# An eleventh table picked by matmul for the last four tiles, and a reordered end, in a recommendation tower

## The edit

Table 4 (1,250 rows, ten chunks of 128) becomes an eleventh picked table, for units 6 and 7 (tiles 12 to 15) alone; in the other units it is gathered as before. Table 2 stays gathered in unit 0. The gathered rows of a tile are divided among five banks so that the last one has one row or two.

The picked features lie in three buffers of six features each, two for a unit, where there were two buffers of ten. The raw tables land in half of eT, in the third buffer and in zT.

The third layer, one output row over 256 samples, is computed in four column groups of TensorE, 64 samples in each; its result is four rows on four partitions. In the last tile one result of the first layer moves ahead of the last transposes, and the next two move behind the second and behind the last run of dots.

```diff
-PICKED_ROWS = {..., 26: 1000, 1: 1250, 2: 1250}
+PICKED_ROWS = {..., 26: 1000, 1: 1250, 2: 1250, 4: 1250}
-LAST_IN = range(1, UNITS)
+SOME_UNITS = {2: range(1, UNITS), 4: (6, 7)}
...
-        pickedT = sb("pickedT", [128, 2, NP, UNIT])
+        pickedT = sb("pickedT", [128, 3, FIRST_HALF, UNIT])
...
+            sp.wait_ge(lo_split, max(k for k in range(NP) if k % RAW == RAW - 1) + 1)
             for part in range(1, PARTS):
                 r = PART_ROWS[part]
                 sp.dma_start(zT[r:128, part, :], zeros_in[0:128 - r, :]).then_inc(weights_loaded, 16)
...
-                    terms = [(w3s[:, c:c + 1], h2[:, c, 0:n]) for c in range(H2C)]
-                to = bank[0:128 if m < MLP - 1 else 1, 0:n]
+                    each = n // GROUPS
+                    for c in range(H2C):
+                        pe.wait_ge(layer_copied, MLP * trip + H1C + c + 1)
+                        for g in range(GROUPS):
+                            op = nc.tensor.matmul(bank[g * GROUP:g * GROUP + 1, 0:each], w3s[:, c:c + 1],
+                                                  h2[:, c, g * each:(g + 1) * each], start=c == 0, stop=c == H2C - 1,
+                                                  tile_position=(0, g * GROUP))
+                    op.then_inc(layer_filled, 1)
+                    return
...
             dense_layer(WHOLE, 0)
+            dense_layer(WHOLE, 1)
             turn_rows(n + 1, 3)
             turn_rows(n + 1, 4)
-            dense_layer(WHOLE, 1)
             dot_products(n + 1, 0)
+            dot_products(n + 1, 1)
             dense_layer(WHOLE, 2)
-            dot_products(n + 1, 1)
             dot_products(n + 1, 2)
+            dot_products(n + 1, 3)
             dense_layer(WHOLE, 3)
-            dot_products(n + 1, 3)
             dense_layer(WHOLE, 4)
             dense_layer(WHOLE, 5)
             turn_pairs(n + 1)
```

More of the change, by code:

```diff
@@ L10 @@
 HALF = GROUP // 2
-PICKED_ROWS = {5: 1000, 11: 1000, 15: 1000, 17: 1000, 18: 1000, 24: 1000, 25: 1000, 26: 1000, 1: 1250, 2: 1250}
+PICKED_ROWS = {5: 1000, 11: 1000, 15: 1000, 17: 1000, 18: 1000, 24: 1000, 25: 1000, 26: 1000, 1: 1250, 2: 1250, 4: 1250}
 PICKED = list(PICKED_ROWS)
-LAST_IN = range(1, UNITS)
+SOME_UNITS = {2: range(1, UNITS), 4: (6, 7)}
 GATHERED = [f for f in range(FEATURES) if f not in PICKED]
@@ L23, with picked_in @@
 ALL = sum(CHUNKS)
-PICKS = [(u, k) for u in range(UNITS) for k in range(NP) if k < NP - 1 or u in LAST_IN]
+def picked_in(u):
+    return sum(1 for f in PICKED if u in SOME_UNITS.get(f, range(UNITS)))
+PICKS = [(u, k) for u in range(UNITS) for k in range(picked_in(u))]
+FIRST_HALF = 6
 BUNCHES = 2
@@ L33 @@
 RAW = 4
-SLOTS = 10
-SKIPPED = 5
+SLOTS = 11
+SKIPPED = (6, 5)
 RUNS = 4
 RUN = HALF * 2 // RUNS
-SLOTS_BEFORE_LAST_RUN = 6
+SLOTS_BEFORE_LAST_RUN = 7
 def bunches_in(n):
@@ L49, in bunches_in @@
     mine = both // 2 if n % UNIT_TILES else both - both // 2
-    return tuple(int(slot != SKIPPED or mine == SLOTS) for slot in range(SLOTS))
+    return tuple(int(slot not in SKIPPED[:SLOTS - mine]) for slot in range(SLOTS))
 SHIFTS = (FEATURES - 1) // 2
@@ L64, with bank_with @@
 PER_BANK = 4
-NB = -(-(NG + 1) // PER_BANK)
+ROWS = NG + NP - picked_in(0)
+NB = -(-ROWS // PER_BANK)
 def gathered_in(n):
-    return GATHERED if n // UNIT_TILES in LAST_IN else GATHERED + PICKED[-1:]
+    return ORDER[:NG + NP - picked_in(n // UNIT_TILES)]
 def bank_of(n, j):
-    return j * PER_BANK, min(PER_BANK, len(gathered_in(n)) - j * PER_BANK)
+    count = len(gathered_in(n))
+    ends = [min(b * PER_BANK, count - (NB - b)) for b in range(NB)] + [count]
+    return ends[j], ends[j + 1] - ends[j]
+def bank_with(n, a):
+    return max(j for j in range(NB) if bank_of(n, j)[0] <= a)
 def gathers_until(n, j):
@@ L145, in build @@
         ids_of = sb("ids_of", [128, ID_SLOTS, UNIT], I32)
-        rows = sb("rows", [128, 2, NG + 1, DIM])
+        rows = sb("rows", [128, 2, ROWS, DIM])
         hi = sb("hi", [128, ALL * DIM], F32R)
@@ L161, in build @@
         h2 = sb("h2", [128, H2C, UNIT])
-        ys = sb("ys", [1, 2, UNIT])
+        ys = sb("ys", [128, 2, UNIT // GROUPS])
         turned = pb("turned")
@@ L187, in build @@
         y_stored = [sem(f"y_stored{k}") for k in range(2)]
-        raw_halves = [pickedT[:, 1, :, :].rearrange("p f b -> p (f b)"), eT[:, 1, :, :].rearrange("p b f -> p (b f)")]
+        eT_1, size = eT[:, 1, :, :].rearrange("p b f -> p (b f)"), max(CHUNKS) * DIM
+        raw = [eT_1[:, 0:size], eT_1[:, size:2 * size], pickedT[:, 2, :, :].rearrange("p f b -> p (f b)"),
+               zT[:, :, :].rearrange("p a b -> p (a b)")]
         def raw_of(k):
-            half, at = raw_halves[k % RAW // 2], k % 2 * max(CHUNKS) * DIM
-            return half[:, at:at + CHUNKS[k] * DIM]
+            return raw[k % RAW][:, 0:CHUNKS[k] * DIM]
         def chunks_of(k):
@@ L222, in pairs_bank @@
             return layer[RESULTS.index(("pairs", n)) % 2] if n < TILES - 3 else numbers
-        all_tables = tables | {PICKED[-1]: picked_tables[-1].rearrange("p (c d) -> (p c) d", d=DIM)}
+        all_tables = tables | {f: picked_tables[PICKED.index(f)].rearrange("p (c d) -> (p c) d", d=DIM) for f in SOME_UNITS}
         block = ctx.enter_context(nc.Block())
@@ L233, in _ @@
                 for a, f in enumerate(gathered_in(n)):
-                    if n >= 2 and a % PER_BANK == 0:
-                        pool.wait_ge(turned_filled, NB * (n - 2) + a // PER_BANK + 1)
+                    if n >= 2 and any(a == bank_of(m, j)[0] for m in (n - 2, n) for j in range(NB)):
+                        pool.wait_ge(turned_filled, NB * (n - 2) + max(bank_with(n - 2, a), bank_with(n, a)) + 1)
                     pool.indirect_dma_start(
@@ L238, in _ @@
                         bass.IndirectOffsetOnAxis(ap=index[:, n, f:f + 1].bitcast(U32), axis=0),
-                    ).then_inc(gathered[n % 2][a // PER_BANK], 16)
+                    ).then_inc(gathered[n % 2][bank_with(n, a)], 16)
         @block.sync
@@ L265, in store_y @@
                 sp.wait_ge(layer_copied, MLP * (trip + 1))
-                sp.dma_start(out[t0 * TILE:t1 * TILE, :].rearrange("b o -> o b"),
-                             ys[:, trip % 2, 0:(t1 - t0) * TILE]).then_inc(y_stored[trip % 2], 16)
+                sp.dma_start(out[t0 * TILE:t1 * TILE, :].rearrange("(g b) o -> g (b o)", g=GROUPS),
+                             ys[0:128:GROUP, trip % 2, 0:(t1 - t0) * TILE // GROUPS]).then_inc(y_stored[trip % 2], 16)
             sp.dma_start(index[:, 0, :], by_tile[:, 0, :]).then_inc(index_loaded[0], 16)
@@ L333, in copy_picks, with place_picked @@
                     if i % BUNCHES == BUNCHES - 1:
+                        half = int(k >= FIRST_HALF)
+                        third, at = (2 * u + half) % 3, (NP if half else FIRST_HALF) - 1 - k
+                        if u == 1 and k == 0:
+                            act.wait_ge(lo_split, NP)
                         if u >= 2 and k == 0:
                             act.wait_ge(picked_placed, 2 * UNIT_TILES * (u - 1))
+                        if u >= 1 and k == FIRST_HALF:
+                            act.wait_ge(picked_placed, 2 * UNIT_TILES * u - 1)
                         act.wait_ge(onehot_used, i + 1)
-                        nc.scalar.copy(pickedT[:, u % 2, NP - 1 - k, :], pick[i // BUNCHES % 2][:, 0:UNIT])\
+                        nc.scalar.copy(pickedT[:, third, at, :], pick[i // BUNCHES % 2][:, 0:UNIT])\
                           .then_inc(pick_copied, 1)
                 picks_seen[0] += count
-            def place_picked(n, part):
+            def place_picked(n, half):
                 u, t = n // UNIT_TILES, n % UNIT_TILES
-                if n >= 2 and part == 0:
+                if n >= 2 and half == 0:
                     act.wait_ge(dots_filled, RUNS * (n - 1))
[L345 to L349, removed]
+                act.wait_ge(pick_copied, FIRST_PICK[u + 1] if half else FIRST_PICK[u] + FIRST_HALF)
+                at, to = (NP - picked_in(u), NP - FIRST_HALF) if half else (0, FIRST_HALF)
+                first = NG + at + (0 if half else NP - FIRST_HALF)
+                nc.scalar.copy(eT[:, n % 2, :, first:first + to - at],
+                               pickedT[:, (2 * u + half) % 3, at:to, t * TILE:(t + 1) * TILE].rearrange("p f b -> p b f"))\
                   .then_inc(picked_placed, 1)
@@ L380, in copy_layer @@
                         act.wait_ge(y_stored[trip % 2], 16 * (trip // 2))
-                    op = nc.scalar.copy(ys[:, trip % 2, 0:n], bank[0:1, 0:n])
+                    op = nc.scalar.copy(ys[:, trip % 2, 0:n // GROUPS], bank[:, 0:n // GROUPS])
                 op.then_inc(layer_copied, 1)
@@ L400, in _ @@
                     place_picked(0, 1)
+            copy_picks(bunches_in(0)[10])
             for n in range(1, TILES - 2):
@@ L418, in _ @@
                 copy_picks(b[5])
+                copy_picks(b[6])
                 copy_turned(n, 3)
-                copy_picks(b[6])
```

(24 more changed lines are left out.)

## What the kernel has to compute

```python
e = jnp.stack([tbl_f[ids[:, f]] for f in range(27)], axis=1)   # 2048 x 27 x 128
z = einsum('bnd,bmd->bnm', e, e)[pairs i < j]                  # 2048 x 351
h = concatenate([z, dense_ctx], axis=1)                        # 2048 x 367
h = maximum(h @ W_top1 + b_top1, 0)
h = maximum(h @ W_top2 + b_top2, 0)
y = h @ W_top3                                                 # 2048 x 1
```

## Baseline

| | us |
|---|---|
| median of 3 runs | 368.95 (367.31 to 370.25) |
| the profiled execution | 368.79 |
| its span in the trace | 367.0 |
| TensorE matmul busy | 335.4 (91%) |
| TensorE weight load busy | 303.4 (83%) |
| VectorE busy | 227.8 (62%) |
| ScalarE busy | 173.4 (47%) |
| GpSimd busy, 272 gathers | 261.1 (71%) |

### Its profile

How to read it: one execution, slowest core, us unless ns; L and a number is a source line. 1 busy time by engine, 2 the same in 40 slices (tenths; PEclk the granted TensorE clock), 3 DMA queues, 4 the chain that set the end, 5 groups by cost and what they waited for, 6 DMA issues and landing times.

```text
span 367.0 us, 13595 instructions
## 1 busy us (share of the span) xinstructions
PE 335.4 (91%) x6138; PEld 303.4 (83%) x6138; DVE 227.8 (62%) x201; ACT 173.4 (47%) x298; POOL 261.1 (71%) x278
## 2 busy tenths in 40 slices
PE   0665799999999999999999999999999999969797
PEld 0564799999998989989998989989998989847585
DVE  3899997977593947567593947567593947111010
ACT  3244164564454544454444544455444544465424
POOL 5777777777777777777777777777777777777600
PEclk9999999999999999999999999999999999999989
DMA  7998754344244333335333333334233432222200
GB/s 182 279 291 257 194 111 104 94 97 101 71 92 86 88 92 84 86 82 102 73 91 88 90 92 87 83 83 102 72 91 87 90 76 63 52 54 59 52 4 0
DMA packets 25693, 36.51 MB, mean 99 GB/s; under 512 B 8683, under 2 KB 19572, under 8 KB 25637
## 3 DMA queue, kind: packets, MB, share of 16 engines
q0 software_dynamic: 8768, 17.97, 20.5%
q1 hardware_dynamic: 16292, 16.53, 17.6%
q10 hardware_dynamic: 576, 1.16, 1.0%
HBM read 35.63 MB, written 0.01 MB: 97 GB/s over the span
## 4 chain that ended last, share of the span: by engine, by line
PE 85%; DMA 4%; issue 4%; POOL 3%; ACT 1%; SPq 1%; DVE 0%; DVEq 0%
PE pick L548 22%; PE pick L549 21%; PE layer L620 18%; PE dots L565 12%; PE turned L528 10%; POOL rows L236 3%; DMA eT<-in_picked 3%; DMA rows<-in_tbl,index 1%; PE layer L590 1%; PE pick L620 1%; SPq L249 1%; ACT pickedT L337 1%; PE numbers L590 0%; DVE pairs L497 0%; PE pick L528 0%
## 5 line engine op out<-in xcount | busy, mean ns | idle before, releaser
L236 POOL DMA_INDIRECT rows<-in_tbl,index x272 | 259.0, 952 | 85.3 <-issue 79.6
L480 DVE TENSOR_TENSOR onehot<-ids_of,numbers 128x1024 fp32r<-128x1024 int32 (+1 forms) x158 | 192.3, 1262 | 89.1 <-PE pick L549 84.6
L548 PE MATMUL pick<-onehot,hi 128*128 128x256 f32 x662 | 170.1, 295 | 22.6 <-DVE lo L489 11.0
L549 PE MATMUL pick<-onehot,lo 128*128 128x256 f32 x662 | 162.6, 283 | 0.0
L548 PEld LDWEIGHTS pick<-onehot,hi 128*128 128x128 f32 x662 | 127.1, 192 | 26.3 <-issue 13.3
L549 PEld LDWEIGHTS pick<-onehot,lo 128*128 128x128 f32 x662 | 127.5, 193 | 0.2
L324 ACT COPY eT<-turned 128x512 f32<-128x512 f32 (+2 forms) x75 | 46.6, 622 | 53.2 <-PE turned L528 52.0
L565 PEld LDWEIGHTS dots<-eT 128*27 128x27 f32 x4096 | 43.6, 105 | 14.9 <-issue 6.7
L337 ACT COPY pickedT<-pick 128x256 f32<-128x256 f32 x79 | 29.4, 372 | 54.2 <-PE pick L549 54.1
L565 PE MATMUL dots<-eT 128*27 128x27 f32 x4096 | 51.8, 193 | 1.9 <-issue 1.3
L528 PE MATMUL turned<-ident,rows 128*128 128x128 f32 x257 | 43.7, 286 | 2.8 <-DMA rows<-in_tbl,index 2.8
(11 more groups left out here) (33 smaller groups left out, 92.2 us busy)
## 6 DMA issues: line engine op xcount, KB each, us to landing
ids_of<-in_picked_ids SPq DMA_DIRECT2D x79, 128.0 KB
rows<-in_tbl,index POOLq DMA_INDIRECT x272
eT<-in_picked SPq DMA_DIRECT2D x4, 512.0 KB, 7.4
pickedT<-in_picked SPq DMA_DIRECT2D x2, 640.0 KB, 4.0
pickedT<-in_picked ACTq DMA_DIRECT2D x2, 512.0 KB, 5.7
pickedT<-in_picked SPq DMA_DIRECT2D x2, 512.0 KB, 7.4
w1s<-in_w SPq DMA_DIRECT2D x1, 768.0 KB
w2s<-in_w SPq DMA_DIRECT2D x1, 512.0 KB
```

The costliest lines, as they stand in the source:

```text
L236: pool.indirect_dma_start(rows[:, n % 2, a, :], None, all_tables[f], bass.IndirectOffsetOnAxis(ap=index[:, n, f:f + 1].bitcast(U32), axis= ...
L480: nc.vector.tensor_tensor(onehot[:, i % RING, 0:n, :], ids_of[:, at % ID_SLOTS, :].unsqueeze(1).to_broadcast([128, n, UNIT]), numbers[:, c ...
L548: nc.tensor.matmul(bank[:, 0:UNIT], hi[:, part], onehot[:, i % RING, c, :], start=first, stop=False)
L549: op = nc.tensor.matmul(bank[:, 0:UNIT], lo[:, part], onehot[:, i % RING, c, :], start=False, stop=last)
```

## Forecast, written ahead of the run

GpSimd's gathers and TensorE were taken to share the limit. The last tile starting about 3 us sooner plus some 1.5 us saved behind it gave 368.95 - 4.5 = 364.4 us, range 361.5 to 368.5.

## Timing with the edit

The kernel now needs 1.4% more time.

The changed kernel takes 373.7 us (median of 4 runs, 372.0 to 376.6) where the kernel before took 368.85 us beside it: the ratio is 1.0136, with a 95% interval of 1.0100 to 1.0172. It is slower by about 1.4%. (A ratio leaves out an execution over 1.5% longer than the fastest of its kernel; here that is one, of the last experiment.) The profiled execution took 372.03 us with a span of 370.2 us, against 367.0 us, so the traces show 3.2 us of the 4.9 us between the medians.

The account below looks back on a forecast made before the run.

Parts of the forecast that it names:

- Four gathers go, the last lands 5.0 us sooner: GpSimd's row gathers: four fewer in tiles 12 to 15, each 1.24 us, so the last lands 5.0 us sooner.
- The picks of table 4: TensorE, units 6 and 7: two picks of ten chunks, 20 matmuls of 0.12 us each, adding 4.8 us in all.
- TensorE reaches the last transposes about 0.6 us later than its own pace now: TensorE before the last tile: 4.8 - 0.6 - 5.6 + 2 = 0.6 us later, plus 0.5 us, inside its 2.33 us wait.
- give back 0.8 us a unit: TensorE's third layer: four column groups side by side, 1.02 to about 0.2 us a unit, 4.0 us over the main loop.
- 2.5 us, of which I count 2: First table loads at the start: 0.66 MB more at 257 GB/s, 2.5 us, of which 2 were counted.
- Behind it some 1.5 us more: Behind the last tile's start: moved result, moved layer and shorter last two third layers save some 1.5 us.
- The other side that I named: Column groups run serially, start shifts TensorE 3 us, it trails today's gathers: about 372 us; slower by over 1%: chance 0.09.

Follow-up runs that it names:

- the last experiment: The change with the old order of results in the last tile put back; 372.0 us, ratio 1.0097 (1.0028 to 1.0165) to the kernel before.

## Review

### Why the prediction was wrong

**The main cause.** The eleventh table lengthened the work of TensorE, which was full, by more than the removed gathers were worth, and so TensorE alone set the end. Without the table, and with the other parts of the change left in, the kernel took 369.38 us, 1.0022 of the kernel before; with it 373.7 us, 1.0136. With the four gathers left out as well and nothing picked in their place it took 365.15 us, 0.9922. The distance from there to the change is the table's cost, about 7.9 us, and it is not the clock's: at a mean granted clock of 0.995 the one took 365.35 us and the other 373.37 and 374.03 us.

The traces of these two kernels place it. At the turn of the first tile's pairs the change is 3.7 us behind (74.74 us against 71.06 us), in the tiles up to the last four it loses 0.8 us more, and in the four tiles in which units 6 and 7 are picked 4.95 us; behind them 1.5 us come back. The 4.95 us are the picks. The 3.7 us at the start are the table's only in part: 1.7 us of them is a stretch at half clock, and one trace without the table, which has such a stretch too, turns the same pairs at 74.14 us. Loaded and split but picked nowhere, the table cost 1.5 us (370.8 against 369.38 us). The gathers' worth is less certain: 3.7 us by the two ratios, 0.9922 and 1.0022, but the runs without the four gathers also had the higher clock (0.991 to 1.000 against 0.981 to 0.991).

**"Four gathers go, the last lands 5.0 us sooner"** was right: the last was issued at 341.25 us and not at 346.24 us.

**The picks of table 4, forty matmuls of 0.12 us, 4.8 us in all,** were right: the four tiles took 4.95 us longer with them.

**"TensorE reaches the last transposes about 0.6 us later than its own pace now"** is the step that failed. TensorE ended the main loop 9.2 us later, where the sum's terms for it give about 2 us (4.8 - 0.6 - 4.0 + 2). The 2.33 us for which it had waited for the last gathers, with the shorter waits around it, were too few to take that up: the last transposes came 4.5 us later (352.06 against 347.53 us), not 3 us sooner. One term of the sum was mis-sized and costs of the start stood in it at nothing:

- *The third layer's column groups "give back 0.8 us a unit", 4.0 us in the main loop.* The third layer itself fell from 0.95 to 0.33 us a unit, counted from its start to that of the next instruction, so 3.1 us for the five units of the main loop. The dots of the same tiles took 2.5 us more, counted in the same way (0.7 us of it in one wait at the transposes behind them), so less than a quarter of the 4.0 us was left there. With ten tables the kernel took 369.38 us with the groups and 368.39 us without, 1.0022 and 0.9996 of the kernel before, with intervals that overlap: no gain is seen.
- *The longer start, "2.5 us, of which I count 2".* In the trace it was 4.7 us (74.74 against 70.08 us at the first tile's pairs). The price of the load itself was about right, 1.5 us by the run that loads and splits the table and picks nothing; the trace shows what the load stands in front of, 1.06 us in which the first transposes wait for zeros that are loaded behind it. With the weights and zeros loaded first, VectorE waited 3.07 us for the table instead and the time stayed at 373.35 us. What the sum had at nothing is the rest. 1.2 us is a wait for ScalarE's copies ahead of the last gathered rows of the first tile, in every kernel here with three buffers of picked features: of the two slots for picks ahead of those rows one is now left empty, and the picks that had covered the copies come behind. The half clock is 1.7 us more, and 0.7 us is not assigned. No run took back the three buffers alone.

**"Behind it some 1.5 us more", from the reordered end,** is not borne out. Putting the old order back gave 1.0097 (1.0028 to 1.0165) against the change's 1.0136 (1.0100 to 1.0172): it was not slower by the 1.5 us, and a smaller difference either way is not resolved. From the last full transposes to the end of the span the kernel before took 19.5 us, 1.7 us of it owed to a half clock, so an estimated 17.8 us without it. The change took 18.1 us there, and the new end with ten tables and four gathers fewer took 19.3 us at full clock. So the traces show no saving; the idle time inside the last dots, 1.36 us in the change and 0.66 + 1.50 us in the other, is about as large as what was to be saved.

**The other side that I named** (column groups one after another, a start 3 us longer, TensorE behind the gathers, 372 us) came near the measured 373.7 us with half of the reason. TensorE did arrive behind the gathers. But the column groups did run side by side, as the third layer's fall from 0.95 to 0.33 us shows; their gain was lost in longer dots. That part of the agreement is luck.

### What to carry to other kernels

When two engines end within two or three microseconds of each other, moving work from one to the other can cost more than it pays; here about 3.7 us of gathers were bought with 4.95 us of picks and 1.5 us of load and split. Before counting a saving on a full engine, look at what runs beside it: a shorter instruction group may only move a wait into the next. For a load added to a start, look at what queues behind it and not only at its bytes.

### What was not expected of the hardware

**Half a clock, now here, now there.** The change was granted 0.50 of TensorE's clock, 1.2 GHz, from just before 42 us on. With ten tables and four gathers fewer, TensorE had stood idle for 1.60 us and 2.07 us ahead of that place, the change for 1.61 us and 2.07 us, and there the clock stayed at 2.4 GHz; its row of that stretch (busy time and instructions of TensorE's matmuls, its weight loads, VectorE, ScalarE and GpSimd, then granted clock, DMA share, GB/s):

```profile
42.00:44.00 2.00, 2.00 (x20) 2.00 (x19) 2.00 (x3) 0.37 (x1) 1.70 (x2) 1.00 0.61 134
```

Twenty matmuls began there in 2 us, where the change began eleven. The kernel before had its half clock late, at 347.8 to 351.2 us, behind the wait for the gathers:

```profile
347.80:351.20 3.40, 3.10 (x75) 2.48 (x73) 0.00 (x0) 1.44 (x3) 0.00 (x0) 0.50 0.08 19
```

The 3.4 us of this stretch at half clock lose 1.7 us of TensorE's work. The mean clock of the timed runs was 0.990 to 0.995 for the change and 0.990 to 1.000 for the kernel before, and at 0.995 the change took 373.37 and 374.03 us and the kernel before 366.95 to 368.35 us. So this is scatter of both and not the cause of the result. What makes the clock fall in one run and not in another was not found.

**Dots may stop for instructions.** The page of the change lists a queue that loads instructions, and its view of transfers from 354.5 to 356.5 us shows one such load, the only transfer there:

```profile
q8 instruction: 50, 0.82, 0.9%
```

```profile
q8 instruction: 1, 0.02, 4.4%
```

TensorE ran 6,282 matmuls and 6,282 weight loads, 12,564 instructions; by 50 loads that is 251 in each, and by 0.82 MB 16.4 KB in each. The kernel before had 48 loads for 12,276. So the 256 matmuls of a tile's dots, with as many weight loads, use up two loads in 2.7 to 3.4 us. The idle time of 1.36 us inside the last dots, which no engine ended, lasts from 356.4 to 357.75 us; the load began 1.3 us before it. Idle times of 0.3 to 1.8 us named "issue" stand inside the dots of the last tiles in every trace read here. The Trainium skill, on the page Advanced Engine Details and Errata, section ISA Cache, gives 256 instructions to a 16 KB line; the trace agrees, with 251 and 16.4 KB. The Trainium skill, on the page Runtime: NRT & Kernel Launch, section Instruction fetch mechanics, calls the cost of crossing such a block "mostly hidden"; 1.36 us of idle time in the last dots is at odds with that, if the loads are its cause. No run here changed the loads alone, so the cause is only argued.
